# Three transformer layers on eight cores: Pool makes the third layer's attention weights during the second feed-forward, works in pieces, and the transposes of the maxima and the stages' beginnings are reordered

## Chip, cores, metric

One Trainium2 chip, 8 cores, one launch, no exchange between the cores. The time is device microseconds of the slowest core. The engines are called TensorE (PE), VectorE (DVE), ScalarE (ACT), Pool (GpSimd) and SP (SyncE, which here only issues DMAs). All data are float32; TensorE multiplies in a reduced format (fp32r), so products are split, as told below.

## What is computed

The input x is 2 x 1024 x 288 (two batches), with a condition vector of 288 per batch. First x is rotated in a 64-dimensional subspace (QR of P, matrix exponential of a skew matrix made from the condition). Then come three transformer layers with adaptive layer norm, 16 heads of 18:

```python
mod = silu(c) @ w_ada + b_ada            # six vectors: shift, scale, gate, twice
h = modulate(layernorm(x), sh_msa, sc_msa)
q, k, v = split(h @ w_qkv + b_qkv)       # layer 2 also normalises q and k per head
o = softmax(q @ k.T * 18 ** -0.5) @ v
x = x + g_msa * (o @ w_proj + b_proj)
h = modulate(layernorm(x), sh_mlp, sc_mlp)
x = x + g_mlp * (gelu(h @ w1 + b1) @ w2 + b2)
```

The feed-forward of layer 1 is a mixture of four experts of 288 -> 1152 -> 288 with weights from the two best (all four are computed for all tokens); layer 2 uses the exact gelu, layer 3 the tanh form.

## The kernel before

**Layout of the work.** Each core takes one batch and 256 of its tokens as its own; it holds the whole sequence of 1024 tokens, rolled so that its own come first, and computes all three layers for it. Only in the last layer are queries, projection and feed-forward limited to the 256 own tokens. The stages, by the profile: rotation 0 to 136 us, attention 1 to 427, projection and preparation 1 to 475, feed-forward 1 (72 steps: 4 experts x 2 chunks of 512 tokens x 9 tiles of the hidden width) to 751, attention 2 to 1090, projection 2 to 1138, feed-forward 2 (18 steps) to 1204, attention 3 to 1341, projection 3 to 1360, feed-forward 3 (9 steps of 256 tokens) to the end.

**Split products.** Every matrix is held as a high part, rounded to fp32r (WH, XH, W1H, W2H), and a low part, raw minus high (WL, XL, W1L, W2L, gl). The 288 rows are two blocks of 128 and a tail of 32; the tail's high and low parts lie in the quarters of one tile (W8, X8, W18). A product is hi x hi + lo x hi + hi x lo, seven matmuls with the tail. Raw weights come by DMA; then one engine casts, and another (or the same) subtracts. In the feed-forward Pool casts the next expert's weights (L1690 to L1693) and subtracts (low_up, L1447 to L1455: one 128x2304 and two 32x1152; low_down, L1458 to L1461: one 128x2592). For the first expert and for layers 2 and 3 Pool does low_up in the projection stage and low_down at the feed-forward's beginning. For the attention's weights of layers 2 and 3 ScalarE casts (Norm.split, L152) and VectorE subtracts (low_weights, L844 to L854, three thirds: queries, keys, values), both in the attention's opening.

**The feed-forward** (L1625). In a step TensorE makes one up tile (L1772), ScalarE takes the gelu twice (L1710 rounded as high part, L1711 in float32), VectorE subtracts (gl, L1743), and TensorE, two steps later, makes the down product (L1787). After each chunk of 9 steps VectorE takes the result from PSUM (L1725), scales it (L1732) and adds it to x (L1736), one tile of 128 tokens in each of the next four steps; in its queue L1732 and L1736 stand behind the step's gl.

**The attention** (L703). Heads go in four groups (quads); a part is a quad and 512 queries (8 parts in layers 1 and 2; in layer 3 four, of 256 queries). A part has 8 steps, one for each key tile: TensorE makes scores (L1254), ScalarE the exponentials (L957), TensorE weighs the values (L1268). The maximum that is subtracted has to be known before: for every part, TensorE makes score tiles only for the maxima (L1228), VectorE reduces each (L1097), combines the halves (a_top, L1110), TensorE transposes the result (the *turn*, L1231), VectorE negates it (a_mh, L1101), and SP stores it by four DMAs as one more row of the stacked queries (L869), so that the scores come out with the maximum subtracted.

**The order of TensorE's work** is written out by the class Plan (L594): a list for the opening (transposes of x, projections, value tiles, the first part's maxima), one list for each step (the next part's maxima and turn, spread evenly by `shift`, and what stands `beside`), and a closing. All engines walk through the same lists. The turn is the last of maxima(g) (L672):

```python
opening += p[0][0::2] + p[0][1::2] + self.merge(self.maxima(0), values[:6] + p[1][:2]) + values[6:]
...
at = (g - 1) * TPB - ahead + (TPB - lead + ahead) * i // len(seq)
(shift[at] if at >= 0 else opening).append(t)
```

p[n] are the projections of quad n, values the eight value tiles. Keepers (keep_clock, L1165) are matmuls of the identity that nobody reads: 20 at an attention's beginning, 2 behind each transpose. VectorE's order in the opening: normalise (L1062, L1063), low_weights of the queries, the bias rows (L1114 to L1124), then the tasks, with the other low_weights between. Pool's: memsets of qz (L925, the zero-padded queries for the maxima) and kr (L928), then the low parts of queries and keys (L934). SP's, for each quad n (L905): alone(2n) loads qz, maxima(2n-1), rows(n) (stack_free, stack_queries, stack_keys), alone(2n+1), maxima(2n).

## Time and profile before

| | us |
|---|---|
| three runs, median (lowest, highest) | 1385.4 (1384.35, 1450.54) |
| profiled execution | 1387.52 |
| its span (core 5, the slowest) | 1385.8 |
| spans of the cores | 1361.9 to 1385.8 |
| mean granted TensorE clock of core 5 | 0.895 |
| busy TensorE, VectorE, ScalarE, Pool | 1178.0, 826.0, 638.9, 227.1 |

The profile is one execution, taken on the slowest core. The granted clock is the share of full speed that the throttle gave to TensorE (1.0 is 2.4 GHz, 0.5 is 1.2 GHz). In a row of the timeline the bracket tells how long the engine sat idle ahead of the instruction and what released it; "x2" groups neighbours of one form.

### The profile page before, as it was taken

Reading aid. Unit: us, or ns where it says so; the run is one execution under the profiler, and the core shown is the slowest. Engines: PE = TensorE matmul, PEld = TensorE weight load, DVE = VectorE, ACT = ScalarE, POOL = GpSimd, SP = SyncE. Lnnn points to the kernel's source line nnn. Section 1 sums busy time; section 2 is a strip of 40 time slices with the busy share of each in tenths; the row PEclk is TensorE's granted clock in tenths of the full one; section 3 lists DMA queues with packets and bytes.
Section 4 is the critical chain, followed back from the end, with each engine's and each line's share of the span. In section 5 each row is a group of like instructions: output and inputs, shape, how many; then the busy total and the mean of one; then the engine's idle time right before and its main releaser. Section 6 shows DMA issues by size and latency. Waiting matters only on the chain. (4 is left out here: it accounts for less than half of the span.)

```text
span 1385.8 us, 20141 instructions; the slowest of 8 cores (1361.9 to 1385.8 us)
## 1 busy us (share of the span) xinstructions
PE 1178.0 (85%) x7385; PEld 765.7 (55%) x7385; DVE 826.0 (60%) x1993; ACT 638.9 (46%) x1006; POOL 227.1 (16%) x165
## 2 busy tenths in 40 slices
PE   5995889889997789797997788989999759888985
PEld 3453643434434679696987664444533438765444
DVE  6887858676743664747345557766585273545524
ACT  3333446565674233242434525666656424354463
POOL 1000210102002162415001001010100040057012
PEclk9999989999998699898998888989899879898597
DMA  7730111120203222200000020202020310013210
GB/s 173 172 113 1 35 31 45 38 57 5 57 1 112 87 80 83 90 1 0 1 1 1 3 59 5 57 6 57 5 57 1 121 47 22 1 41 82 70 59 9
DMA packets 20934, 65.28 MB, mean 47 GB/s; under 512 B 6952, under 2 KB 11032, under 8 KB 18916
## 3 DMA queue, kind: packets, MB, share of 16 engines
q1 hardware_dynamic: 18208, 59.56, 15.0%
q0 software_dynamic: 2304, 3.54, 1.1%
q8 instruction: 59, 0.97, 0.3%
q10 hardware_dynamic: 324, 0.89, 0.3%
q14 instruction: 39, 0.32, 0.1%
HBM read 42.55 MB, written 0.33 MB: 31 GB/s over the span
## 5 line engine op out<-in xcount | busy, mean ns | idle before, releaser
L1097 DVE TENSOR_REDUCE n_stats<-a_psM 128x1 f32<-128x512 f32 x520 | 330.6, 685 | 124.3 <-PE a_psM L1228 97.2
L957 ACT ACTIVATE a_shared<-a_psS 128x1024 f32<-128x1024 f32 (+1 forms) x320 | 285.6, 940 | 184.6 <-PE a_psS L1254 183.9
L1743 DVE TENSOR_TENSOR g_gl<-g_g,g_gh 128x512 fp32r<-128x512 f32 (+1 forms) x99 | 87.1, 882 | 183.8 <-ACT g_g L1711 183.5
L1228 PE MATMUL a_psM<-a_kh,a_qz 64*128 64x512 f32 x468 | 174.1, 493 | 15.5 <-DVE n_stats L1097 5.0
L1268 PE MATMUL a_psO<-a_shared,a_v 128*32 128x512 f32 (+1 forms) x1280 | 172.5, 614 | 0.8 <-ACT a_shared L957 0.7
L1254 PE MATMUL a_psS<-a_qr,a_kr 55*128 55x512 f32 (+1 forms) x640 | 157.9, 439 | 6.1 <-ACT a_shared L957 3.2
L1228 PEld LDWEIGHTS a_psM<-a_kh,a_qz 64*128 64x128 f32 x468 | 72.3, 196 | 154.8 <-DVE n_stats L1097 121.4
L1254 PEld LDWEIGHTS a_psS<-a_qr,a_kr 55*128 55x128 f32 x640 | 87.1, 208 | 40.2 <-ACT a_shared L957 24.5
L1710 ACT ACTIVATE g_gh<-g_psU,f_b1e 128x512 fp32r<-128x512 f32 (+1 forms) x63 | 41.6, 661 | 119.4 <-PE g_psU L1772 119.3
L1787 PE MATMUL g_psA<-f_W2H,g_gh 128*128 128x288 f32 x234 | 71.6, 306 | 13.3 <-DVE g_gl L1743 8.5
L1787 PE MATMUL g_psA<-f_W2L,g_gh 128*128 128x288 f32 x234 | 71.1, 304 | 0.0
L1787 PE MATMUL g_psA<-f_W2H,g_gl 128*128 128x288 f32 x234 | 70.9, 303 | 0.0
L1710 ACT ACTIVATE g_gh<-g_psU,g_b1e 128x512 fp32r<-128x512 f32 x36 | 24.9, 691 | 85.5 <-PE g_psU L1772 85.5
L1097 DVE TENSOR_REDUCE n_stats<-a_psS 128x1 f32<-128x512 f32 x56 | 35.7, 683 | 39.4 <-PE a_psS L1222 20.3
L1525 PE MATMUL p_ps<-early_wp,room 128*128 128x288 f32 x144 | 47.2, 496 | 11.5 <-DVE early_wp L1443 8.1
L1787 PEld LDWEIGHTS g_psA<-f_W2H,g_gh 128*128 128x128 f32 x234 | 45.9, 196 | 17.3 <-DVE g_gl L1743 15.0
L1772 PE MATMUL g_psU<-f_XH,f_W1H 128*128 128x512 f32 (+1 forms) x126 | 41.2, 411 | 14.1 <-ACTq L1700 14.1
L1787 PE MATMUL g_psA<-g_W2H,g_gh 128*128 128x288 f32 x144 | 44.0, 305 | 10.1 <-DVE g_gl L1743 10.1
L1268 PEld LDWEIGHTS a_psO<-a_shared,a_v 128*32 128x32 f32 x1280 | 26.4, 113 | 45.8 <-issue 33.6
L1165 PE MATMUL a_psO<-ident 128*128 128x128 f32 x192 | 32.9, 334 | 20.1 <-PEq L79 20.1
L1450 POOL TENSOR_TENSOR f_W1L<-f_raw,f_W1H 128x2304 fp32r<-128x2304 f32 x3 | 15.8, 5256 | 197.8 <-ACT f_W L1549 197.8
L1787 PEld LDWEIGHTS g_psA<-f_W2H,g_gl 128*128 128x128 f32 x234 | 45.9, 196 | 2.1
(323 smaller groups left out, 2295.1 us busy)
## 6 DMA issues: line engine op xcount, KB each, us to landing
r_wc<-in_w_cond SPq DMA_DIRECT2D x6, 1741.5 KB
f_raw<-in_w SPq DMA_DIRECT2D x5, 1728.0 KB, 8.6
f_raw<-in_w SPq DMA_DIRECT2D x6, 1296.0 KB, 11.0
room<-in_wqkv SPq DMA_DIRECT2D x3, 2304.0 KB, 9.4
a_qr<-a_qh SPq DMA_DIRECT2D x64, 72.0 KB
a_kr<-a_kh SPq DMA_DIRECT2D x56, 72.0 KB
a_qz<-a_qh SPq DMA_DIRECT2D x64, 36.0 KB
a_qr<-a_ql SPq DMA_DIRECT2D x32, 72.0 KB
```

What stands on the lines that cost most here:

```text
L957: act.activation(probs[kt % 2][:, 2 * pr:2 * pr + 2, :], psS[:, 2 * pr:2 * pr + 2, 0:QW], ACT.Exp, scale=SCALE).then_inc(ex, 1)
L1097: r = dve.tensor_reduce(mx[:, h * TPW + t, c:c + 1], ps, AX, ALU.max)
L1165: pe.matmul(psO[:, 0:P], k["ident"][:, :], k["ident"][:, :], start=True, stop=True)
L1228: r = pe.matmul(ps, qz[n % 2][rows, h % 2, t * P:(t + 1) * P], kh[unit % 2][rows, keys], start=True, stop=True)
L1254: r = pe.matmul(psS[:, h, 0:QW], kr[n % STACKS][rows, h // 2, kt * P:(kt + 1) * P], qr[n % STACKS][rows, h // 2, half * QW:(half + 1) * QW ...
L1268: r = pe.matmul(psO[HP * h:HP * (h + 1), 0:QW], v[:, kt, n * P + HP * h:n * P + HP * (h + 1)], probs[kt % 2][:, h, :], start=(kt == 0), st ...
L1450: pool.tensor_tensor(W1L[:, :, :], ff.raw1[:, 0:2, :], W1H[:, :, :].bitcast(F32), ALU.subtract).then_inc(ff.h_ok, 1)
L1525: r = pe.matmul(ps[:, n % 4, 0:C], o, wpg[:, q, :], start=(q == 0), stop=(q == QUADS - 1))
L1710: act.activation(gh[:, g % GS, :], psU[:, g % GS, 0:ch], func, bias=bias)
L1743: dve.tensor_tensor(gl[:, g % GS, :], g32[:, g % GS, :], gh[:, g % GS, :].bitcast(F32), ALU.subtract).then_inc(glow, 1)
L1772: r = pe.matmul(psU[:, g % GS, 0:ch], lhs, rhs, start=(a == 0), stop=(a == len(terms) - 1))
L1787: r = pe.matmul(psA[:, t, 0:C], lhs[:, h % GS, cols], rhs[e % 2][:, kt, :], start=(kt == 0 and a == 0), stop=(kt == KT - 1 and a == 2))
```

## The change

Five parts. (1) In the second feed-forward Pool makes WH, W8 and WL of the third layer's attention (split_whole: 18 casts and 24 subtractions of 256 columns); ScalarE's casts, VectorE's low_weights and the waits on them go from the third attention, whose tensors are allocated before that feed-forward. (2) Pool's casts and subtractions of the feed-forward weights go in pieces of 288 columns. (3) The turn stands one step later, as the third task of that step's list; in the openings one more value tile stands in front of it. (4) At the attentions' beginnings Pool's memsets wait for VectorE's normalisation (kr in layer 1, qz in layers 1 and 2), layer 2's bias rows go behind the value weights' low parts, its value tiles stand elsewhere, and SP's order for a quad is alone(2n), maxima(2n-1), queries, alone(2n+1), keys, maxima(2n). (5) Other numbers of keepers: 9 (layer 1) or 18 at the start, 5 or 8 ahead of the first projection, 4 ahead of the first var (layer 2 only has it), 14 (layer 2) or 4 ahead of the first maximum.

```diff
+    def split_whole(self, pool, raw, copied, done):
+        cuts = [slice(c, c + 256) for c in range(0, NQKV, 256)]
+        for cols in cuts:
+            for f in range(2):
+                pool.tensor_copy(self.WH[:, f, cols], raw[:, f, cols])
+            r = pool.tensor_copy(self.W8[:, cols], raw[:, 2, cols])
+        r.then_inc(copied, 1)
+        pool.wait_ge(copied, 1)
+        for cols in cuts:
+            for f in range(2):
+                r = pool.tensor_tensor(self.WL[:, f, cols], raw[:, f, cols], self.WH[:, f, cols].bitcast(F32), ALU.subtract)
+        r.then_inc(done, 1)
+        for b in (1, 3):
+            part = slice(HP * b, HP * (b + 1))
+            pool.wait_ge(done, 1 + b // 2)
+            for cols in cuts:
+                r = pool.tensor_tensor(self.W8[part, cols], raw[part, 2, cols], self.W8[part, cols].bitcast(F32), ALU.subtract)
+            r.then_inc(done, 1)
...
+        maxima, turn = self.maxima(0)[:-1], self.maxima(0)[-1:]
         if norm:
-            opening += [("bcen", 0, 0)] + p[0][0:cut:2] + p[0][1:cut:2] + values[0:1] + p[0][cut:cut + 2] + values[1:2] + p[0][cut + 2:]
-            opening += self.merge(self.maxima(0), self.merge(p[1][:cut], values[2:ahead])) + p[1][cut:cut + 2]
+            opening += [("bcen", 0, 0)] + p[0][0:cut:2] + p[0][1:cut:2] + p[0][cut:cut + 2] + values[0:1] + p[0][cut + 2:]
+            opening += self.merge(maxima, self.merge(p[1][:cut], values[1:5])) + values[5:6] + turn + p[1][cut:cut + 2]
         elif self.few:
-            opening += p[0] + p[1] + values[:5] + self.merge(self.maxima(0), p[2] + values[5:6]) + values[6:] + p[3]
+            opening += p[0] + p[1] + values[:5] + self.merge(maxima, p[2] + values[5:6]) + values[6:7] + turn + values[7:] + p[3]
         else:
-            opening += p[0][0::2] + p[0][1::2] + self.merge(self.maxima(0), values[:6] + p[1][:2]) + values[6:]
+            opening += p[0][0::2] + p[0][1::2] + self.merge(maxima, values[:6] + p[1][:2]) + values[6:7] + turn + values[7:]
...
-                (shift[at] if at >= 0 else opening).append(t)
+                if t[0] == "turn":
+                    turns.append((at + 1, t))
+                else:
+                    (shift[at] if at >= 0 else opening).append(t)
+        for at, t in turns:
+            shift[at].insert(min(2, len(shift[at])), t)
...
-                    rows(n)
+                    stack_free(sp, n)
+                    stack_queries(sp, n)
                     alone(2 * n + 1)
+                    stack_keys(sp, n)
...
-            for z in qz:
-                pool.memset(f(z[:, :, :]), 0.0).then_inc(zeros_ok, 1)
             for n in range(QUADS):
+                if n == 0 and prepared:
+                    pool.wait_ge(xn_ok, CPB)
                 for i in (range(STACKS) if n == 0 else ()) if norm else range(n, min(n + 1, STACKS)):
                     pool.memset(f(kr[i][:, :, :]), 1.0).then_inc(ones_ok, 1)
+                if n == 0 and qz:
+                    pool.wait_ge(xn_ok, CPB)
+                    for z in qz:
+                        pool.memset(f(z[:, :, :]), 0.0).then_inc(zeros_ok, 1)
...
-            low_weights(dve, w_lo, 0)
-            bias_rows()
+            if not whole:
+                low_weights(dve, w_lo, 0)
+            if not norm:
+                bias_rows()
...
                 if a == CPB * (FT + 1) + int(norm):
-                    low_weights(dve, wv_lo, 2)
+                    if not whole:
+                        low_weights(dve, wv_lo, 2)
+                    if norm:
+                        bias_rows()
...
+                        if e == 0:
+                            keep_clock(5 if prepared else 8)
...
+                    if n == 0:
+                        keep_clock(4)
                     after(pe, "qk", n, NT - 1)
...
+                    if n == 0 and e == 0:
+                        keep_clock(14 if norm else 4)
...
-            keep_clock(20)
+            keep_clock(9 if prepared else 18)
...
-    pool.tensor_tensor(W1L[:, :, :], ff.raw1[:, 0:2, :], W1H[:, :, :].bitcast(F32), ALU.subtract).then_inc(ff.h_ok, 1)
+    for f in range(2):
+        for cols in CUTS:
+            r = pool.tensor_tensor(W1L[:, f, cols], ff.raw1[:, f, cols], W1H[:, f, cols].bitcast(F32), ALU.subtract)
+    r.then_inc(ff.h_ok, 1)
...
-    pool.tensor_tensor(W2L[:, :, :], ff.raw2[:, :, :], W2H[:, :, :].bitcast(F32), ALU.subtract).then_inc(ff.split, 1)
+    for kt in range(KT):
+        r = pool.tensor_tensor(W2L[:, kt, :], ff.raw2[:, kt, :], W2H[:, kt, :].bitcast(F32), ALU.subtract)
+    r.then_inc(ff.split, 1)
...
+            if following is not None:
+                pool.wait_ge(wqkv_in, 16 * (l + 2))
+                following.split_whole(pool, room[:, 0:FT * NQKV].rearrange("p (f n) -> p f n", f=FT), w_copied, w_split)
```

The two 32-row subtractions of low_up and the casts at L1691 to L1693 are cut in the same way. `whole` is layer 3, `prepared` layer 1, `norm` layer 2; CPB is 2, the chunks of 512 tokens.

## Rows read from the trace of the kernel before

**Rows 1.** The page, busy us (share of the span) and instructions of each engine

```profile
PE 1178.0 (85%) x7385; PEld 765.7 (55%) x7385; DVE 826.0 (60%) x1993; ACT 638.9 (46%) x1006; POOL 227.1 (16%) x165
```

**Rows 2.** Busy time by stretch: us, PE, PEld, DVE, ACT, POOL, granted clock, DMA

```profile
187.00:194.00 7.00, 7.00 (x20) 4.37 (x19) 0.00 (x0) 0.65 (x2) 0.00 (x0) 0.52 0.08 22
547.00:571.00 24.00, 16.21 (x83) 13.86 (x81) 22.80 (x12) 6.35 (x10) 23.12 (x8) 0.89 0.00 1
794.00:799.00 5.00, 0.67 (x10) 0.49 (x3) 0.91 (x2) 3.47 (x6) 4.81 (x4) 0.89 0.12 30
799.00:808.00 9.00, 9.00 (x24) 5.33 (x23) 4.37 (x7) 0.69 (x2) 0.00 (x0) 0.50 0.37 89
```

**Rows 3.** ScalarE's first gelu L1710, 505 to 660: idle before it (us, times); one undisturbed

```profile
  PE g_psU L1772: 107.6, 38
...
579.59 0.69 ACT L1710 ACTIVATE g_gh<-g_psU,g_b1e 128x512 fp32r<-128x512 f32 x1 [11.20 <-PE g_psU L1772]
...
652.68 0.69 ACT L1710 ACTIVATE g_gh<-g_psU,f_b1e 128x512 fp32r<-128x512 f32 x1 [1.95 <-PE g_psU L1772]
```

**Rows 4.** Timeline of Pool and VectorE, 620 to 645 (first feed-forward, an expert's preparation)

```profile
622.42 1.15 POOL L1692 CAST g_W<-f_raw 128x1152 fp32r<-128x1152 f32 x1
623.51 2.82 POOL L1693 CAST g_W2H<-f_raw 128x2592 fp32r<-128x2592 f32 x1
626.29 5.36 POOL L1450 TENSOR_TENSOR g_W1L<-f_raw,g_W1H 128x2304 fp32r<-128x2304 f32 x1
...
622.90 1.21 DVE L1743 TENSOR_TENSOR g_gl<-g_g,g_gh 128x512 fp32r<-128x512 f32 x1 [1.07 <-ACT g_g L1711]
...
626.67 5.29 DVE L1736 TENSOR_TENSOR x<-x,g_tb 128x288 f32<-128x288 f32 x1
...
643.72 0.69 DVE L1743 TENSOR_TENSOR g_gl<-g_g,g_gh 128x512 fp32r<-128x512 f32 x1
...
644.88 0.46 DVE L1736 TENSOR_TENSOR x<-x,g_tb 128x288 f32<-128x288 f32 x1
```

**Rows 5.** Timeline of Pool: its first instruction after the second feed-forward; a small subtraction

```profile
1205.33 1.80 POOL L928 MEMSET a_kr<- 128x2048 f32 x1 [61.57 <-POOLq L79]
...
1240.27 0.75 POOL L934 TENSOR_TENSOR a_ql<-a_t,a_qh 128x256 fp32r<-128x256 f32 x1
```

**Rows 6.** Timeline of VectorE, second projection stage

```profile
1113.71 2.48 DVE L1345 TENSOR_SCALAR p_xn<-x,p_mv,p_rstd 128x288 f32<-128x288 f32 x1
...
1116.51 2.76 DVE L1383 TENSOR_TENSOR f_XL<-p_y,f_XH 128x512 fp32r<-128x512 f32 x1
```

**Rows 7.** Timeline of Pool and TensorE, beginning of the third feed-forward

```profile
1360.72 5.72 POOL L1461 TENSOR_TENSOR f_W2L<-f_raw,f_W2H 128x2592 fp32r<-128x2592 f32 x1 [5.29 <-POOLq L79]
...
1366.77 0.40 PE L1787 MATMUL g_psA<-f_W2H,g_gh 128*128 128x288 f32 x1 [1.46 <-DVE g_gl L1743]
```

**Rows 8.** Timeline of VectorE and TensorE, opening of the third attention

```profile
1214.50 1.21 DVE L849 TENSOR_TENSOR a_WL<-room,n_WH 128x1024 fp32r<-128x1024 f32 x1
1215.75 1.40 DVE L853 TENSOR_TENSOR n_W<-room,n_W 32x512 fp32r<-32x512 f32 x2
...
1221.43 0.80 PE L1159 MATMUL a_psS<-a_XH,n_WH 128*128 128x256 f32 x2 [3.40 <-DVE a_X L1080]
```

**Rows 9.** Timeline of VectorE and TensorE, opening of the first attention

```profile
138.93 1.71 DVE L1062 TENSOR_SCALAR a_v<-x,n_mv,n_rstd 128x288 f32<-128x288 f32 x1
...
141.46 0.42 DVE L1062 TENSOR_SCALAR a_v<-x,n_mv,n_rstd 128x288 f32<-128x288 f32 x1
...
136.60 7.55 PE L1165 MATMUL a_psO<-ident 128*128 128x128 f32 x40 [5.89 <-PEq L79]
```

**Rows 10.** The turn L1231: TensorE's idle time before all 20 (us, times); one in a steady part

```profile
  DVE a_top L1110: 23.0, 19
...
284.43 0.27 PE L1231 MATMUL a_psM<-ident,a_top 128*16 128x128 f32 x1 [1.08 <-DVE a_top L1110]
...
285.05 2.49 SPq L869 DMA_DIRECT2D a_qr<-a_mh  x4
```

More of the change, by code:

```diff
@@ L139, with __init__ @@
 class Norm:
-    def __init__(self, nc, ctx, tag):
+    def __init__(self, nc, ctx, tag, low):
         sb = lambda n, s, dt=F32: ctx.enter_context(nc.sbuf_tensor(tag + n, s, dt))
@@ L146, in __init__ @@
         self.W8 = sb("W8", [P, NQKV], F32R)
+        self.WL = sb("WL", [P, 2, NQKV], F32R) if low else None
         self.stats = sb("stats", [P, TPB, 6])
@@ L649, in __init__ @@
                 (beside[at] if at >= 0 else opening).append(t)
-        shift = [[] for _ in range(self.parts * TPB)]
+        shift, turns = [[] for _ in range(self.parts * TPB)], []
         for g in range(1, self.parts):
@@ L1196, in fill @@
                     if e == 0:
-                        pe.wait_ge(wv_lo, 3)
+                        if not whole:
+                            pe.wait_ge(wv_lo, 3)
                         pe.wait_ge(one_ok, 4)
@@ L1453, in low_up @@
         rows = slice(32 * b, 32 * b + 32)
-        pool.tensor_tensor(W18[rows, :], ff.raw1[rows, 2, :], W18[rows, :].bitcast(F32), ALU.subtract).then_inc(ff.h_ok, 1)
+        for cols in CUTS:
+            r = pool.tensor_tensor(W18[rows, cols], ff.raw1[rows, 2, cols], W18[rows, cols].bitcast(F32), ALU.subtract)
+        r.then_inc(ff.h_ok, 1)
     pool.wait_ge(ff.h_ok, 4 * e + 4)
@@ L1622, in _, with feed_forward @@
                 dve.wait_ge(g_dve, next(done))
-def feed_forward(nc, d, k, l, x, room, wqkv_in, ff, out=None, stored=None):
+def feed_forward(nc, d, k, l, x, room, wqkv_in, ff, following, out, stored):
     moe, n_exp = ff.moe, ff.n_exp
@@ L1690, in _ @@
                 pool.tensor_copy(b1e[p][:, :], b1[:, e, :])
-                pool.tensor_copy(W1H[p][:, :, :], raw1[:, 0:2, :])
-                pool.tensor_copy(W18[p][:, :], raw1[:, 2, :]).then_inc(h_ok, 1)
-                pool.tensor_copy(W2H[p][:, :, :], raw2[:, :, :]).then_inc(ff.h2_ok, 1)
+                for cols in CUTS:
+                    for f in range(2):
+                        pool.tensor_copy(W1H[p][:, f, cols], raw1[:, f, cols])
+                    r = pool.tensor_copy(W18[p][:, cols], raw1[:, 2, cols])
+                r.then_inc(h_ok, 1)
+                for kt in range(KT):
+                    r = pool.tensor_copy(W2H[p][:, kt, :], raw2[:, kt, :])
+                r.then_inc(ff.h2_ok, 1)
                 pool.wait_ge(h_ok, 4 * e + 1)
@@ L1810, in build @@
                     attention(nc, d, k, l, x, room, wqkv_in, oT, early, norm)
+                if l == 1:
+                    last_early = EarlyWeights(nc, ctx, 2, True)
+                    last_norm = Norm(nc, ctx, "n2_", True)
                 ff = FeedTensors(nc, fed, l, early)
                 project_and_prepare(nc, d, k, l, x, oT, ff, early)
-                feed_forward(nc, d, k, l, x, room, wqkv_in, ff, out if l == 2 else None, stored)
+                feed_forward(nc, d, k, l, x, room, wqkv_in, ff, last_norm if l == 1 else None, out if l == 2 else None, stored)
 _OUT = ((OWN, C), "float32")
```

29 lines of the change are left out of this document (17 added, 12 removed).

## The prediction

> **What bounds the kernel now.** I read the page first: TensorE is busy 85% of the span, Pool 16% [rows 1]. Then busy time by stretch: in one stretch of the first feed-forward (mixture of experts) TensorE works only 16.2 of 24 us while Pool works 23.1; in the attentions the granted clock shows stretches at about 0.5 [rows 2]. The reader is to see two losses: holes in TensorE's work beside Pool, and matmuls at 1.2 instead of 2.4 GHz behind waits.
>
> The first loss is sized at ScalarE's first gelu instruction (L1710), one per step. Between 505 and 660 us it waits 107.6 us in 38 times for its matmuls [rows 3]. Undisturbed it waits 1.95; 38 of those are 74.5, so 33.1 us are too much, all of it in five long waits, of which the longest is 11.20. Why, the timeline of Pool and VectorE tells: x + tb (L1736, 0.46 us when free) takes 5.29 us, and ends within 0.4 us of the end of Pool's 5.36 us subtraction (L1450) [rows 4]. The two do not get through together when both take two inputs from SBUF; VectorE's low half gl (L1743) comes late, and TensorE waits for it. The preparations of three experts' weights (1 to 3) do this.
>
> **The change part by part.**
>
> *Pool's work in pieces.* Pool takes 0.75 us for a 128x256 subtraction [rows 5], 5.36 for 128x2304 and 5.72 for 128x2592 [rows 4, 7]: about 2.2 ns an element and 0.18 us an instruction, so 0.80 us for a piece of 288. Eight pieces of low_up make 6.5 us for 5.36, nine of low_down 7.2 for 5.72. Casts of 128x1152 and 128x2592 take 1.15 and 2.82 us [rows 4]: 0.83 ns an element and 0.19 an instruction; 21 pieces cost 9 us for 6.1. Preparing an expert grows from some 23 to 29 us of Pool's own time, and to some 36 with VectorE taking turns, within the 58 us of an expert's 18 steps of 3.23 us: hidden. What matters is how long VectorE is kept out: one piece, if it gets in between two. It does get in between two Pool instructions with no wait between them: gl starts at 622.90 beside a cast that ends at 623.57, and ends at 624.11, while the next cast, begun at 623.51, runs to 626.33 [rows 4]. With 0.8 us at most ahead of each of gl, L1732 and L1736, the three take 0.69 + 0.46 + 0.46 + 2.4 = 4.0 us (L1732 set equal to L1736) of a 3.23 us step, but only on the steps that have all three; their neighbours have slack. I leave 1 us of loss for all three preparations: **-32 us** of 33.1 (bounds -33, and rival A, if VectorE gets in only where Pool waits).
>
> The same lock lies in the three project stages: L1345 (normalisation, 128x288) takes 2.48 us and the low half L1383 2.76 [rows 6], where the former's shape takes 0.42 free (L1062) [rows 9]. Six long L1345 by some 2 us and one L1383 make 14 us in three stages. In pieces up to 0.8 us of each stays, and low_up ends later by 1.6 us and low_down by 1.5. Of that, the last feed-forward's low_down is on the path: the first matmul of the down product starts at 1366.77, just after Pool's 1360.72 + 5.72 [rows 7], so 1.5 come back there and an estimated 1 in the other two. Of the 14 I take a third, as VectorE is not last on all of it: **-4.5 +2.5 = -2** (bounds -9 and +4).
>
> *Pool makes layer 3's weights in the second feed-forward.* Pool lies idle there for 61.57 us [rows 5]. It gets 18 casts of 0.40 and 24 subtractions of 0.75, 25 us, which end some 25 us before the stage does. VectorE's gl (0.69 us of a 3.2 us step) waits one piece at most, beside ScalarE's 1.95 us of idle time per step: **0** (bounds 0 and +3, or rival A).
> In layer 3 ScalarE's splits go, which are not last there, and three low_weights of VectorE, 2.6 us each (1.21 and 1.40) [rows 8]. The projections' first matmul waited 3.40 us for VectorE's X8 [rows 8], behind the first of them: it starts 2.6 us earlier; the keys' second half stood behind the second, another 2.6, of which I take 1.9, since the copies on ScalarE are late next; the third lay beside other work: **-4.5** (bounds -2.6 and -7.9).
>
> *Turns later.* The turn (L1231, which transposes the maxima) stands on TensorE's queue behind VectorE's last combination; the 20 turns lose 23.0 us in 19 waits [rows 10]. Three are in the openings, about 2.1 us each, and in the first layer the clock is then 0.52 from 187 to 194 [rows 2], two value tiles at half rate. With one more value tile in front the wait is covered. Per opening 2 us, and for the clock 3.5 in layer 1 (7 us at half rate) and, set by the same pattern, 4 and 2 in the others, of which I take half: **-6 -5 = -11** (bounds -6, -16).
> The 16 steady ones wait 1.08 us each [rows 10], 16.7 in all. One step later they find their operand ready. But mh (L1101), SP's four row stores and their landing also come up to one step (2.7 us) later, and the next part's scores wait for these rows. In the steady part shown, the turn is at 284.43 and the stores are issued from 285.05 to 287.54 [rows 10]; the scores that need them are due two steps of 2.7 us after the turn, at 289.8; with a landing of an estimated 1.5 us (two stores' time) the slack is below 1 us. So in layer 1 and half of layer 2 I let the stall move from the turn to the scores, and give 7 of 16.7: **-7** (bounds +5, where a missed landing costs more than the turn did, and -16.7).
>
> *Order at the beginnings.* Pool's memsets move behind VectorE's normalisation: in layer 1 L1062 takes 1.71 us once where 0.42 is free [rows 9], and two others 0.9; 2.2 us, and one of the same kind in layer 2, 1.2. They now lie beside low_weights, and no row shows a memset beside a VectorE instruction with two inputs: between nothing and the 3.9 us of the memsets, I take 1, since L1062, which slowed, slowed by a part of a memset only. The Trainium skill ("SBUF — State Buffer", section "Who interferes with whom") says that a VectorE instruction with two SBUF inputs collides with a Pool instruction that reads SBUF, not with one that only writes it. By that sentence alone it would be 0; no row here shows it.
> In layer 2 the bias rows (an estimated 2 us of VectorE) go behind the first projection's inputs, so that it comes 2 us earlier. There TensorE works 0.67 of 5 us, waiting for stacked queries, and then 9 us at 0.50 [rows 2]; two stretches like it stand before (8 us at 0.60, 9 at 0.66). At full clock the three would give 4.5 + 3.2 + 3.0 = 10.7. The new keepers (dummy matmuls; 20 take 7.55 us at a stage's beginning [rows 9], so 0.2 at full clock to 0.4 each) go ahead of the first projection (8), of var (4) and of the maxima (14): mostly in idle time, up to 3 us where the operand is ready. I count two thirds of the clock: -7. Nine keepers for 20 at layer 1's beginning end 4 us earlier, of which VectorE's own chain lets 2 through. SP's order lets qz's loads go ahead of the keys' rows: -1.
> **-2.2 -1.2 +1 -2 -7 -2 -1 = -14.4** (bounds -4, -22).
>
> *Clock of the steady parts.* Fewer waits may raise it in the steps too; nothing here says how much: **0** (bounds 0, -6).
>
> Sum: -32 -2 +0 -4.5 -11 -7 -14.4 = -71; the openings' items overlap (a wait that one removes is the room in which another works), which I set at +4: -67. The profiled execution took 1387.5 us (span 1385.8), 2 us above the median of 1385.4; 1387.5 - 67 = **1320 us**.
>
> **The rivals.**
> *A. Pool's pieces run as one.* If VectorE gets in only where Pool waits on a semaphore, the groups of a preparation are 9 us of casts, then 6.5, 3.2, 3.2 and 7.2, 29 us, where the subtractions before made 17. Beyond the slack that is an estimated 6 us more for each of three: +18 instead of -32. The 25 us of new work in the second feed-forward block gl: +15. The project stages lose 10 more, low_down's length 3. With -33 from the rest: 1387.5 + 46 - 33 = **1400 us**, slower than before. It decides where VectorE's turn comes after a group, not after a piece. Against it: gl at 622.90 [rows 4]. The Trainium skill ("GPSIMD Engine Reference", section 2.1 "Instruction dispatch") has each Pool core take instructions from the queue by itself, so a core could begin the next before all have ended one; that is what this rival needs, and the row at 622.90 speaks against it.
> *B. The openings don't keep the clock.* The keepers are too few or in the wrong place, and the turns' stalls all move to the scores. For it: 16 turns with under 1 us of slack, and waits on DMA that no new order shortens. Of -32.4 for turns and order only -14 stay: **1338 us**.
> *C. All comes through.* The steady turns give 16.7, the project stages 5 more and layer 3's clock 2: 17 on top, **1303 us**. Against it: that same slack.
> *D. The change doesn't do what it says:* Pool's split comes too late for layer 3, whose projections then wait as before: +4.5, inside the range.
>
> **How the numbers follow.** Forecast 0.60 (by itself 1308 to 1332, with D), C 0.14, B 0.18, A 0.08. The range leaves out A and the far ends of C and B: **1296 to 1348**. A measurement of this kernel tells about 2% (28 us) from no change; below 1358 is faster: forecast, C and B, **0.92**. A lies within 2% for the most: same **0.06**, slower **0.02**.
>
> **What would show it.** Right: in the first feed-forward L1710 never waits over 4 us and L1736 never runs over 1.4. Pool's split ends before the second feed-forward does, and layer 3 has no L849. L1231 waits less than 5 us in all, and stalls behind it show on the scores (L1254), released by the stored rows. The clock in the openings stays above 0.8. Wrong: gl or L1736 of 3 us and more beside a row of Pool's pieces (A); new waits of 1 us and more for the stored rows at most parts' beginnings, or openings at 0.5 as before (B).

## The result and the profile after

The changed kernel takes 1314.0 us (median of four runs, 1311.71 to 1317.85). Against the kernel before, the ratio is 0.9491, 95% interval 0.9452 to 0.9531: 5.1% faster. The profiled execution took 1314.57 us with a span of 1312.8 on its slowest core; before it was 1387.52 and 1385.8, so 73.0 us are gone between the two profiles, where 67 were forecast. In some executions one die's cores are granted a lower clock than the other's and the time is longer; ratios, and the times given below, are of the executions without that. The page of the kernel after, first the span, then busy time by engine and the granted clock in 40 slices [rows 1 has the busy time before]:

```profile
span 1312.8 us, 20471 instructions; the slowest of 8 cores (1300.3 to 1312.8 us)
...
PE 1147.6 (87%) x7449; PEld 750.2 (57%) x7449; DVE 780.8 (59%) x1984; ACT 632.3 (48%) x1000; POOL 297.6 (23%) x387
...
PEclk9999899999998699999998889899899779897967
```

Pool works 70 us more, some 27 of them on the third layer's weights, and only the last feed-forward waits longer for it (below). VectorE is busy 45 us less: some 8 are the three low_weights that Pool took over [rows 8], most of the rest was time in which its instructions stood beside Pool's [rows 4, 6].

The slowest core is not the same core from run to run, and core 5 of the profile before was 14 us over its median core. So the stages are compared by medians: for each of the eight cores the start of the first TensorE instruction of every stage is read from the trace, and the table has the median over the cores of each stage's length. "Open" is an attention up to its first scores, "steady" from there to the first matmul of the projection stage, "proj" the projection and preparation, "FF" the feed-forward.

| median core, us | whole span | open 1 | steady 1 | proj 1 | FF 1 | open 2 | steady 2 | proj 2 | FF 2 | open 3 | steady 3 | proj 3 | FF 3 |
|---|---|---|---|---|---|---|---|---|---|---|---|---|---|
| before | 1371.5 | 57.0 | 230.1 | 47.8 | 278.2 | 78.1 | 262.0 | 41.4 | 67.0 | 65.6 | 63.5 | 19.1 | 24.7 |
| after | 1303.5 | 52.3 | 223.2 | 46.7 | 244.2 | 70.6 | 261.4 | 37.9 | 67.4 | 58.2 | 61.2 | 17.3 | 28.5 |
| after_again | 1305.5 | 52.2 | 223.9 | 45.8 | 244.4 | 69.6 | 261.0 | 37.5 | 67.3 | 58.2 | 61.5 | 17.4 | 27.7 |
| pieces_alone | 1334.5 | 55.9 | 231.0 | 46.0 | 243.9 | 78.2 | 264.4 | 37.9 | 67.3 | 65.7 | 63.6 | 17.3 | 27.7 |
| whole_pool | 1346.0 | 52.4 | 224.1 | 48.2 | 277.4 | 71.7 | 262.3 | 41.6 | 67.0 | 58.1 | 62.3 | 18.8 | 24.7 |
| pieces_double | 1313.4 | 52.5 | 223.1 | 47.7 | 250.0 | 70.8 | 261.4 | 39.5 | 67.1 | 57.8 | 62.1 | 19.0 | 25.2 |
| turns_back | 1318.8 | 53.2 | 226.6 | 45.5 | 244.3 | 72.5 | 261.8 | 37.9 | 67.4 | 61.0 | 63.2 | 17.4 | 28.6 |
| sp_back | 1324.5 | 52.5 | 239.0 | 46.5 | 244.1 | 70.6 | 265.2 | 37.6 | 67.4 | 58.1 | 61.3 | 17.4 | 27.7 |
| order_back | 1329.1 | 54.3 | 239.2 | 45.5 | 244.1 | 74.5 | 265.8 | 37.7 | 67.3 | 58.5 | 61.0 | 17.3 | 27.7 |
| keepers_back | 1310.8 | 53.3 | 224.6 | 46.0 | 244.2 | 73.2 | 261.1 | 37.8 | 67.4 | 60.1 | 62.0 | 17.4 | 28.1 |
| no_split | 1310.4 | 52.2 | 223.3 | 46.2 | 244.1 | 70.3 | 261.6 | 37.7 | 67.4 | 62.0 | 62.6 | 17.4 | 27.8 |
| split_wide | 1304.8 | 52.2 | 223.9 | 45.5 | 244.0 | 70.4 | 261.2 | 38.0 | 67.5 | 58.1 | 61.5 | 17.3 | 27.7 |
| counted_down | 1301.5 | 52.4 | 224.3 | 46.1 | 244.1 | 70.0 | 260.9 | 37.5 | 67.4 | 58.1 | 62.4 | 17.4 | 23.6 |
| counted_again | 1301.7 | 52.5 | 224.2 | 45.6 | 244.0 | 70.3 | 260.8 | 38.0 | 67.3 | 58.2 | 62.5 | 17.4 | 23.7 |

The changed kernel ran twice (after, after_again): its stages agree within 1.1 us and its whole spans within 2.0, and that is the measure for the table. From before to after: the first feed-forward -34.0, the three openings -19.6, the three steady parts -9.8, the three projection stages -6.4, the last feed-forward +3.8, the second +0.4; together -65.6. (Medians of stages need not add up to the median of the spans, which fell by 68.0.)

In the first feed-forward ScalarE's first gelu (L1776, L1710 before) waits 71 times, by the view of that line over the whole stage, first before, then after:

```profile
  PE g_psU L1772: 176.7, 71
```

```profile
  PE g_psU L1838: 144.7, 71
```

That is 32.0 us less waiting. Both sums hold one wait of 7.02 us at the stage's very beginning, which the change does not touch. Of the others the longest is 11.20 us before and 2.82 after, where 1.96 is normal: some 34 us were too much before, and some 2 are left. The timeline after, VectorE and then Pool beside it (compare [rows 4]):

```profile
535.13 1.07 DVE L1798 SCALAR_TENSOR_TENSOR g_tb<-g_tb,g_cwe,f_gate 128x288 f32<-128x288 f32 x1
536.23 0.95 DVE L1802 TENSOR_TENSOR x<-x,g_tb 128x288 f32<-128x288 f32 x1
...
537.85 1.33 DVE L1809 TENSOR_TENSOR g_gl<-g_g,g_gh 128x512 fp32r<-128x512 f32 x1
...
533.84 8.00 POOL L1503 TENSOR_TENSOR f_W1L<-f_raw,f_W1H 128x288 fp32r<-128x288 f32 x8
541.92 9.68 POOL L1509 TENSOR_TENSOR f_W<-f_raw,f_W 32x288 fp32r<-32x288 f32 x8
551.68 8.25 POOL L1518 TENSOR_TENSOR f_W2L<-f_raw,f_W2H 128x288 fp32r<-128x288 f32 x9
```

The sum L1802 takes 0.95 us beside Pool's pieces where it took 5.29, and 0.46 when free. Pool pays for it: nine pieces of low_down (L1518) take 8.25 us here, and 6.88 at the beginning of the second feed-forward, where VectorE has no sums to make:

```profile
1073.62 6.88 POOL L1518 TENSOR_TENSOR f_W2L<-f_raw,f_W2H 128x288 fp32r<-128x288 f32 x9 [12.18 <-POOLq L79]
```

The eight subtractions of 32 rows take 9.68 us, where two whole ones took 5.76; the gelu's waits above show no cost of that.

The last feed-forward got longer. Timeline of Pool and TensorE at its beginning, then busy time by stretch (us, PE, PEld, DVE, ACT, POOL, granted clock, DMA):

```profile
1284.02 7.39 POOL L1518 TENSOR_TENSOR f_W2L<-f_raw,f_W2H 128x288 fp32r<-128x288 f32 x9 [1.14 <-POOLq L79]
...
1291.51 0.58 PE L1853 MATMUL g_psA<-f_W2H,g_gh 128*128 128x288 f32 x1 [2.36 <-DVE g_gl L1809]
```

```profile
1284.00:1292.00 8.00, 5.30 (x23) 5.07 (x24) 1.82 (x3) 3.69 (x7) 7.39 (x9) 0.50 0.00 0
1292.00:1297.00 5.00, 5.00 (x25) 5.00 (x24) 0.43 (x1) 0.84 (x2) 0.00 (x0) 0.52 0.00 0
```

The row names gl as what released the down product, but all three gl had ended by 1290.8; Pool's nine pieces end at 1291.41, 0.1 us ahead of it. TensorE began the stage at half its clock, and behind this wait it goes on so until 1297. Before, after the same beginning with a shorter wait [rows 7], it was at full clock 6 us into the stage:

```profile
1367.00:1372.00 5.00, 5.00 (x42) 5.00 (x42) 1.24 (x4) 1.81 (x5) 0.00 (x0) 1.00 0.01 3
```

### The profile page after: what moved, and what is told of

It is laid out like the page before. It is cut to its first block and busy times, and to the rows that moved or that the text cites. A ratio compares the mean times of both kernels' runs of the same rounds, so it can differ in the third digit from the quotient of the medians.

```text
span 1312.8 us, 20471 instructions; the slowest of 8 cores (1300.3 to 1312.8 us)
## 1 busy us (share of the span) xinstructions
PE 1147.6 (87%) x7449; PEld 750.2 (57%) x7449; DVE 780.8 (59%) x1984; ACT 632.3 (48%) x1000; POOL 297.6 (23%) x387
## 3 DMA queue, kind: packets, MB, share of 16 engines
q1 hardware_dynamic: 18208, 59.56, 16.7%
## 5 line engine op out<-in xcount | busy, mean ns | idle before, releaser
L1276 PE MATMUL a_psM<-a_kh,a_qz 64*128 64x512 f32 x470 | 168.3, 479 | 19.6 <-DVE n_stats L1132 11.0
L1809 DVE TENSOR_TENSOR g_gl<-g_g,g_gh 128x512 fp32r<-128x512 f32 (+1 forms) x99 | 77.1, 780 | 181.4 <-ACT g_g L1777 181.2
L1302 PE MATMUL a_psS<-a_qr,a_kr 55*128 55x512 f32 (+1 forms) x640 | 152.8, 429 | 10.2 <-DMA a_qr<-a_mh 5.7
L1276 PEld LDWEIGHTS a_psM<-a_kh,a_qz 64*128 64x128 f32 x470 | 69.2, 190 | 153.9 <-DVE n_stats L1132 120.4
L1302 PEld LDWEIGHTS a_psS<-a_qr,a_kr 55*128 55x128 f32 x640 | 85.1, 205 | 44.2 <-ACT a_shared L990 23.7
L1776 ACT ACTIVATE g_gh<-g_psU,f_b1e 128x512 fp32r<-128x512 f32 (+1 forms) x63 | 41.5, 659 | 105.7 <-PE g_psU L1838 105.5
L1853 PE MATMUL g_psA<-f_W2H,g_gh 128*128 128x288 f32 x234 | 70.4, 301 | 3.3 <-DVE g_gl L1809 2.4
L957 POOL MEMSET a_kr<- 128x2048 f32 x8 | 14.4, 1813 | 250.5 <-DVE a_v L1098 132.3
L1853 PE MATMUL g_psA<-f_W2H,g_gl 128*128 128x288 f32 x234 | 69.6, 298 | 0.0
L1503 POOL TENSOR_TENSOR f_W1L<-f_raw,f_W1H 128x288 fp32r<-128x288 f32 x24 | 21.0, 910 | 196.7 <-ACT f_W L1607 196.7
L1776 ACT ACTIVATE g_gh<-g_psU,g_b1e 128x512 fp32r<-128x512 f32 x36 | 24.8, 690 | 71.4 <-PE g_psU L1838 71.4
L1205 PE MATMUL a_psO<-ident 128*128 128x128 f32 x256 | 40.4, 316 | 20.5 <-PEq L79 20.5
L967 POOL TENSOR_TENSOR a_ql<-a_sq,a_qh 128x512 fp32r<-128x512 f32 x8 | 10.1, 1284 | 195.7 <-ACT a_sq L1050 195.7
L1132 DVE TENSOR_REDUCE n_stats<-a_psS 128x1 f32<-128x512 f32 x54 | 34.3, 683 | 32.6 <-PE a_psS L1270 20.0
L1205 PEld LDWEIGHTS a_psO<-ident 128*128 128x128 f32 x256 | 37.9, 230 | 22.0 <-issue 21.8
```

What stands on the lines that cost most here:

```text
L1132: r = dve.tensor_reduce(mx[:, h * TPW + t, c:c + 1], ps, AX, ALU.max)
L1205: pe.matmul(psO[:, 0:P], k["ident"][:, :], k["ident"][:, :], start=True, stop=True)
L1276: r = pe.matmul(ps, qz[n % 2][rows, h % 2, t * P:(t + 1) * P], kh[unit % 2][rows, keys], start=True, stop=True)
L1302: r = pe.matmul(psS[:, h, 0:QW], kr[n % STACKS][rows, h // 2, kt * P:(kt + 1) * P], qr[n % STACKS][rows, h // 2, half * QW:(half + 1) * QW ...
L1503: r = pool.tensor_tensor(W1L[:, f, cols], ff.raw1[:, f, cols], W1H[:, f, cols].bitcast(F32), ALU.subtract)
L1776: act.activation(gh[:, g % GS, :], psU[:, g % GS, 0:ch], func, bias=bias)
```

## The experiments

### Pool's pieces: alone, undone, twice as wide

```diff
 # pieces_alone: the kernel before, with only the cuts of Pool's casts, low_up and low_down
+    for f in range(2):
+        for cols in CUTS:
+            r = pool.tensor_tensor(W1L[:, f, cols], ff.raw1[:, f, cols], W1H[:, f, cols].bitcast(F32), ALU.subtract)
...
 # whole_pool: the changed kernel, the same cuts undone (split_whole keeps its pieces)
 # pieces_double: the changed kernel, 576 columns
-CUTS = [slice(c, c + C) for c in range(0, FF, C)]
+CUTS = [slice(c, c + 2 * C) for c in range(0, FF, 2 * C)]
...
-    for kt in range(KT):
-        r = pool.tensor_tensor(W2L[:, kt, :], ...
+    for kt in range(0, KT, 2):
+        r = pool.tensor_tensor(W2L[:, kt:min(kt + 2, KT), :], ...
```

> The kernel before with Pool's feed-forward work in pieces and nothing else. Theory: -32 in the first feed-forward, -2 to -4 in the project stages, +2 to +4 in the last feed-forward: about 1353 us, so nearly half of the whole gain. If the pieces count as one group (rival A of the prediction): 1385 to 1420 us.

> The changed kernel with Pool's casts and subtractions of the feed-forward weights in whole instructions again (layer 3's attention weights still in pieces). If VectorE is kept out for the length of one Pool instruction: the first feed-forward takes some 32 us more (244.6 to about 276), L1802 shows instructions of 5 us beside Pool's, the project stages some 3 to 5 us more together, the last feed-forward 1.5 to 3 us less, for Pool's last subtraction takes 5.7 us for 7.4; about 1346 us. If the first feed-forward's gain came from something else (order, clock): 1312 to 1320 us.

> The changed kernel with pieces twice as wide in low_up, low_down and the casts of the up weights (576 columns: 1.42 us a subtraction where 288 take 0.80). If VectorE waits for one piece: L1802 and gl beside Pool take up to 1.4 us more than free, not 0.6, and the first feed-forward grows by 3 to 18 us over 244.2, to 247 - 262. If VectorE gets in only by luck or at Pool's semaphore waits, the width does not matter: 244 as now, or 277 as with whole instructions.

Measured: pieces_alone 1340.91 us, ratio 0.9728 (0.9707 to 0.9750), and FF 1 at 243.9; whole_pool 1354.23, ratio 0.9815 (0.9768 to 0.9862), FF 1 at 277.4; pieces_double 1333.28, ratio 0.9639 (0.9569 to 0.9708), FF 1 at 250.0. In whole_pool the projection stages return 6.7 us too, more than the 3 to 5 expected. The whole time of pieces_double is 19 us over the changed kernel's, its median core 9.9: two of its cores took 265 and 266 us in FF 1, and why is open. The line x + tb in FF 1, shortest/median/longest in ns, with pieces of 288 (the changed kernel), of 576, and whole:

```profile
L1802 DVE TENSOR_TENSOR x<-x,g_tb x32: 457/459/957, 498.7 to 701.4; 128x288 f32<-128x288 f32 x32
```

```profile
L1802 DVE TENSOR_TENSOR x<-x,g_tb x28: 457/459/1586, 500.8 to 704.8; 128x288 f32<-128x288 f32 x28
```

```profile
L1790 DVE TENSOR_TENSOR x<-x,g_tb x32: 457/458/5843, 508.5 to 737.9; 128x288 f32<-128x288 f32 x32
```

The longest grows with the width of Pool's instruction: 0.50 us over the free time, 1.13, 5.39. VectorE gets in after each piece, and it need not wait for a semaphore of Pool's; the rival of groups is out, by the width and by pieces_alone, which wins 34.3 us in FF 1 alone where that rival had 18 lost. Twice the width costs FF 1 5.8 us, at the low end of the 3 to 18 expected. It also shows the other side: FF 3 is 25.2 instead of 28.5 (Pool's five pieces take 6.45 us there, nine took 7.39), and proj 3 is 1.7 longer. Neither width is best everywhere.

### The turns, and SP's order behind them

```diff
 # turns_back: the changed kernel, turns at the end of maxima again
-                if t[0] == "turn":
-                    turns.append((at + 1, t))
-                else:
-                    (shift[at] if at >= 0 else opening).append(t)
-        for at, t in turns:
-            shift[at].insert(min(2, len(shift[at])), t)
+                (shift[at] if at >= 0 else opening).append(t)
...
 # sp_back: the changed kernel, SP's order of before
-                    stack_free(sp, n)
-                    stack_queries(sp, n)
+                    rows(n)
                     alone(2 * n + 1)
-                    stack_keys(sp, n)
...
 # order_back: sp_back, and Pool's memsets first, the bias rows and layer 2's value tiles where they were
```

> The changed kernel with the turns at their old places, in the steps and in the openings. Theory (turns pay by waits and by the clock behind them): the steady parts return their 8.1, 3.6 and 2.8 us and the openings about 6: +20, 1335 us, and TensorE waits about 23 us for a_top again. Rival (the stall had only moved to the scores, and the steady parts won by the other edits): +6 at most, 1314 to 1321 us, and the waits of L1302 for the stored rows fall from 5.7 us to 0.

> The changed kernel with the old order at the beginnings: Pool's memsets first, layer 2's bias rows before its transposes, its value tiles where they were, SP's rows in one piece; keepers, turns, pieces and Pool's split as changed. Theory: L1062's place shows 0.9 to 1.7 us again beside the memsets (first opening +2.2, second +1.2), the second opening +2 by the bias rows, qz's wait +1.5: +6, about 1320 us. Rival (VectorE's chain is not last in the openings once the keepers are there): within 2 us of 1314.

> The changed kernel with SP's old order alone (for a quad: queries and keys, then qz of its second part); the turns later, as changed. With the whole order of the beginnings undone the first steady part had grown by 16 us (223.2 to 239.2) and not by the 1.5 expected, with three waits for qz of 9.5 us in all. If that is the later turn, behind which SP's queue brings 20 us of rows ahead of qz: the first steady part is 236 to 241 us here too, about 1330 us in all. Rival (memsets or bias rows did it): 223 to 226, 1314 to 1318 us.

turns_back: 1329.15 us, ratio 0.9633 (0.9592 to 0.9674). The steady parts return 3.4, 0.4 and 2.0 us, the openings 0.9, 1.9 and 2.8: 11.4 in all (the whole span of the median core 15.3), between the theory (20) and the rival (6 at most). Of the theory the waits came back; of the rival, the scores' waits for the stored rows went to 0. A part of the steady gain stayed; sp_back, below, bears on that. TensorE's idle time ahead of the turns (us, times), after and in turns_back [rows 10]:

```profile
  DVE a_top L1145: 6.5, 14
```

```profile
  DVE a_top L1140: 23.6, 20
```

And what TensorE waits for in layer 1's first scores and steady part after the change (us in total, times, longest):

```profile
PE a_psS L1302 <- DMA a_qr<-a_mh: 3.7, 3, 2.0
```

So the waits for a_top come down by 17 us, from 23.6 to 6.5, and 5.7 us (3.7 here, 2.0 in layer 2) come up at the scores, for the stored rows: the move that was forecast for most of the parts happens in four places. More comes up at a third place, which neither theory nor rival named. The maxima (L1271, L1276) wait longer for VectorE's reductions (n_stats); first in turns_back, layers 1 and 2, then with the later turns:

```profile
PE a_psM L1274 <- DVE a_top L1140: 7.6, 7, 1.1
PE a_psM L1271 <- DVE n_stats L1127: 1.4, 4, 0.5
...
PE a_psM L1274 <- DVE a_top L1140: 9.6, 8, 2.0
PE a_psM L1271 <- DVE n_stats L1127: 3.3, 3, 1.5
```

```profile
PE a_psM L1279 <- DVE a_top L1145: 2.1, 6, 0.4
PE a_psM L1276 <- DVE n_stats L1132: 3.9, 10, 0.4
...
PE a_psM L1279 <- DVE a_top L1145: 1.7, 5, 0.4
PE a_psM L1276 <- DVE n_stats L1132: 7.1, 12, 1.8
```

In these stretches (layer 2's holds its opening's turn) the turns wait 13.4 us less, the maxima 6.3 us more, and the scores 4.3 us more (5.7 less 1.4 at layer 1's very first scores). So 10.6 of the 13.4 us only moved.

order_back was the surprise. It was expected to cost 6 us; it takes 1351.69 (1334.7 in the profiled execution, which the table shows), ratio 0.9727 (0.9623 to 0.9831), the first steady part 239.2 us instead of 223.2, which is 9 us longer than before the change. sp_back undoes SP's part alone: 1330.08 us, ratio 0.9635 (0.9553 to 0.9718), and the first steady part at 239.0. The memsets and bias rows are only in the openings: +2.0, +3.9, +0.3 in order_back, against +0.2, 0, -0.1 in sp_back. Waits in the first steady part of sp_back, and its busy time and clock (columns as above), then the same stretch of the changed kernel:

```profile
PE a_psM L1274 <- DMA a_qz<-a_qh: 8.2, 3, 3.0
```

```profile
189.00:428.00 239.00, 211.79 (x1384) 92.90 (x1385) 148.63 (x250) 142.24 (x157) 15.43 (x11) 0.93 0.13 30
```

```profile
189.00:411.00 222.00, 203.38 (x1380) 89.64 (x1379) 147.98 (x249) 140.74 (x156) 15.45 (x11) 0.97 0.14 32
```

SP's queue in sp_back, the stores behind a turn and the loads of qz that come next but for the rows of a quad:

```profile
278.97 2.48 SPq L896 DMA_DIRECT2D a_qr<-a_mh  x4
...
299.48 2.93 SPq L909 DMA_DIRECT2D a_qz<-a_qh  x4
```

The stores of mh wait for the turn; behind them stand 18 us of the quad's rows, and only then qz for its second part. With a later turn the whole queue is later, and the maxima wait for qz three times: 8.2 us of waits. The other 8.4 us are TensorE's own work, 211.79 for 203.38 us with as many instructions, for the clock is lower (0.93 to 0.97). It falls right behind these waits: two of them end at 303.9 and 369.3, and then

```profile
305.00:311.00 6.00, 5.85 (x25) 2.12 (x25) 4.00 (x8) 2.64 (x3) 0.00 (x0) 0.50 0.02 4
370.00:376.00 6.00, 5.91 (x24) 2.22 (x26) 4.00 (x8) 2.61 (x3) 0.00 (x0) 0.50 0.03 7
```

The four combinations of the two edits, first steady part: both old 230.1 and 231.0 (before, pieces_alone); SP's order alone 226.6 (turns_back); later turns alone 239.0; both 223.2. Later turns lose 8 us without the order and win 3.4 with it. (The two kernels with both old lack the keepers and the other edits as well, so the 8 us are not the turns' alone; the 15.8 us between 239.0 and 223.2 are SP's order alone, with later turns.)

### Keepers

```diff
-                        if e == 0:
-                            keep_clock(5 if prepared else 8)
...
-                    if n == 0:
-                        keep_clock(4)
...
-                    if n == 0 and e == 0:
-                        keep_clock(14 if norm else 4)
...
-            keep_clock(9 if prepared else 18)
+            keep_clock(20)
```

> The changed kernel with the keepers of before (20 at an attention's beginning, none ahead of the first projection, var and maxima); order and turns as changed. Theory (keepers hold the clock): the second opening returns most of its 7.5 us, stretches at 0.5 to 0.6 ahead of and in the first maxima are back, the first opening some 2 to 3 us later by the 22 records more at its start; in all +7 to +10, about 1322 us. Rival (they cost what they give): within 3 us of 1314, with the clock lower and fewer records.

Measured: 1323.69 us, ratio 0.9582 (0.9497 to 0.9666), an interval that overlaps that of the changed kernel; by the table the openings return 1.0, 2.6 and 1.9 us, 5.5 in all, under the theory's 7 to 10 and over the rival's 3. Busy time and clock ahead of the first maximum of layer 2 and behind it, in keepers_back and then in the changed kernel:

```profile
742.00:748.00 6.00, 1.69 (x58) 1.45 (x47) 2.02 (x3) 4.68 (x8) 4.91 (x4) 0.91 0.11 27
748.00:754.00 6.00, 6.00 (x16) 3.47 (x16) 2.88 (x5) 0.60 (x1) 0.03 (x1) 0.52 0.33 79
```

```profile
738.00:743.00 5.00, 5.00 (x96) 4.76 (x88) 2.29 (x4) 4.92 (x8) 3.51 (x3) 1.00 0.11 25
743.00:752.00 9.00, 8.12 (x36) 5.09 (x36) 6.26 (x10) 1.95 (x4) 1.46 (x2) 1.00 0.33 75
```

Without the new keepers TensorE works 1.7 of 6 us, waiting for a DMA, and the 6 us after that run at 1.2 GHz (0.52); with them it works through, and the next 9 us are at 2.4 (1.00). That is [rows 2] again and what the theory said, though of the second opening's 7.5 us only a third hangs on it.

### Layer 3's weights

```diff
 # no_split: made by ScalarE and VectorE in the third opening again
-    prepared, whole = l == 0, l == 2
+    prepared, whole = l == 0, False
...
 # split_wide: one instruction of 1536 columns for six
-        cuts = [slice(c, c + 256) for c in range(0, NQKV, 256)]
+        cuts = [slice(0, NQKV)]
```

> The changed kernel without Pool's split of layer 3's attention weights: ScalarE casts and VectorE subtracts in the third opening again. Theory: the third opening takes 4.5 to 8 us more (57.7 to 62 - 66), the second feed-forward 0 to 0.5 less: 1319 to 1322 us. Rival (the opening's gain is turn and keepers, and VectorE's subtractions lie beside waits): 1313 to 1316 us. If the pieces had cost the second feed-forward anything, it would be over 1 us shorter.

> The changed kernel with split_whole in instructions of all 1536 columns instead of 256 (2.15 ns an element: some 3.5 us for each of the 4 subtractions). If the pieces are what keeps this work free: gl waits up to 3.5 us beside them, TensorE's slack of 2 to 4 us in a step is eaten, and the second feed-forward takes 2 to 8 us more than 67.4. If the slack covers even these: 67 to 68 us, and the pieces bought nothing here.

no_split: 1316.62 us, ratio 0.9559 (0.9511 to 0.9607), below the 1319 to 1322 expected; its interval overlaps that of the changed kernel, so the whole time alone does not settle it. The stages do: the third opening is 62.0 for 58.2, 3.8 us, and FF 2 is 67.4 either way. The steady part behind it is 62.6 for 61.2, which counted_down and counted_again show too (62.4, 62.5) with nothing changed there, so these 1.4 us are not shown to come from the split. The low parts are back on VectorE's path ahead of its first X8, as in [rows 8]:

```profile
1150.31 1.22 DVE L876 TENSOR_TENSOR a_WL<-room,n_WH 128x1024 fp32r<-128x1024 f32 x1
```

split_wide went against my theory. Its 1536-column subtractions keep gl waiting (timeline of VectorE and Pool in FF 2):

```profile
1102.88 3.03 DVE L1809 TENSOR_TENSOR g_gl<-g_g,g_gh 128x512 fp32r<-128x512 f32 x1 [2.44 <-ACT g_g L1777]
1106.12 7.61 DVE L1809 TENSOR_TENSOR g_gl<-g_g,g_gh 128x512 fp32r<-128x512 f32 x2 [0.20 <-ACT g_g L1777]
...
1101.85 7.42 POOL L170 TENSOR_TENSOR n_WL<-room,n_WH 128x1536 fp32r<-128x1536 f32 x2
```

and yet FF 2 takes 67.5 us for 67.4. What TensorE waits for gl in that stage (us in total, times, longest):

```profile
PE g_psA L1853 <- DVE g_gl L1809: 0.3, 1, 0.3
```

So TensorE's two steps of lead cover gl of 3.0 to 4.0 us, some 3 us late, where gl is VectorE's only work in the step. The pieces of split_whole bought nothing here. (1324.18 us, ratio 0.9547, 0.9486 to 0.9608. Two of its eight cores had 255.5 us in FF 1, ahead of anything that the edit touches; the other six had 244. Two cores of after_again had 255 us there as well, at a granted clock of 0.90 where the others had 0.98.)

### The last feed-forward

```diff
-        r = pool.tensor_tensor(W2L[:, kt, :], ...)
-    r.then_inc(ff.split, 1)
+        pool.tensor_tensor(W2L[:, kt, :], ...).then_inc(ff.split, 1)
...
-                    sp.wait_ge(split, e)
+                    sp.wait_ge(split, KT * e)
...
-                    if m == 0:
-                        pe.wait_ge(split, e + 1)
+                    if c == 0:
+                        pe.wait_ge(split, KT * e + kt + 1)
```

> The changed kernel with a count for every piece of low_down: TensorE's down product waits for the one piece that it reads and not for all nine. Theory (the last feed-forward lost 3.8 us because its first down product waits for Pool's 7.4 us): it comes back from 28.5 to 25 us or less, the other two gain up to 2 us each: 1307 to 1311 us. Rival (it was gl, late beside Pool's pieces, or the clock of a stage that begins with Pool's work): 28 us as now.

> The changed kernel once more, as the measure for the next run on the same chip: 1311 to 1318 us, last feed-forward 28.5 us.

> The changed kernel with low_down counted piece by piece, once more beside the changed kernel on one chip. Theory: the last feed-forward 23.6 us for 28.5, the others the same: 4 to 5 us less than the changed kernel. Rival (the time goes to the slowest core by other ways and 5 us of one stage don't show): within 1 us.

FF 3 comes down to 23.6 and 23.7 us, from 28.5 and 27.7, and below the 24.7 of before. Busy time and clock at the beginning of FF 3 in counted_again:

```profile
1283.00:1291.00 8.00, 7.85 (x44) 7.78 (x45) 2.01 (x4) 4.54 (x9) 7.28 (x9) 0.67 0.00 0
1291.00:1296.00 5.00, 5.00 (x43) 5.00 (x42) 1.49 (x4) 2.53 (x6) 0.00 (x0) 1.00 0.02 5
```

The first down product no longer waits for Pool, TensorE works 7.85 of 8 us instead of 5.30, and the clock is back at 1.00 where it stayed at 0.52. So of the 4 to 5 us some 2.4 were the wait (the row at 1291.51) and the rest the half clock, which goes on 5 us longer behind it. The other two feed-forwards gain nothing (244.0, 67.3). Whether it beats the changed kernel in time stays open: counted_down 1312.9 us, ratio 0.9506 (0.9409 to 0.9602); on one chip counted_again 1312.97, ratio 0.9476 (0.9422 to 0.9529), beside after_again 1314.71, ratio 0.9482 (0.9440 to 0.9523). The median core is 3.8 us better, but the slowest core decides and scatters by more (counted_again from 1308.77 to 1320.37, after_again from 1313.08 to 1318.29). No version here is shown to beat the changed kernel.

## Why the prediction came out, step by step

The total was near (1320 for 1314.0, within the range), and the largest term came out by its mechanism; that the rest sums up so well is in part luck, for four terms are off in size, with errors that cancel, and two mechanisms were missed: what stands behind the turn on SP's queue, and that a later turn makes the maxima wait.

**Pieces, -32 and -2.** Right in mechanism and size: -34.0 in FF 1 by the table, confirmed from both sides by pieces_alone (-34.3) and whole_pool (+33.2). In the projection stages -6.4, with +0.4 and +3.8 in the other feed-forwards: -2.2. The parts of that sum were mis-sized: the projection stages gave 6.4 where 4.5 was taken, and the last feed-forward lost 3.8 where 1.5 was. The step that failed there is "so 1.5 come back there": it counted Pool's longer work and not the half clock, which goes on for 5 us behind the wait; counted_down gives both back. Two slips in the working change nothing: 38 waits of 1.95 us are 74.1 and not 74.5, and 0.83 ns an element with 0.19 us an instruction makes 2.34 us of the cast that took 2.82.

**Layer 3's weights, 0 and -4.5.** Right: FF 2 67.4 with and without, 3.8 us in the third opening. But of the reason, that gl waits for one piece at most, split_wide shows that the pieces aren't needed: the slack holds a gl that is some 3 us late.

**Turns in the openings, -11.** Too much: 5.6 by turns_back. The three waits went from 2.0 - 2.2 us to 0.4 each, 5.1 us, and 1.4 came up at layer 1's first scores, for the stored rows: 3.7 us net. The term that was too large is the clock behind the waits: of the 5 us taken for it, about 2 are left.

**Steady turns, -7.** The three steady parts gave 9.8, of which turns_back returns 5.8. The rest was not separated: with old turns the first part is 3.5 to 4.4 us shorter than in the kernels of old turns and old order, which lack the new keepers too. That a stall would move to the scores was right in kind; it comes to 5.7 us with the one at layer 1's first scores. That the maxima would wait 6.3 us more for VectorE was not foreseen, and it is as large: this is the second missed mechanism. So the size came out near for a reason that the forecast had only in half.

**Order, -14.4.** The keepers were -9 in it and measure 5.5; memsets, bias rows and value tiles were -4.4 and measure 6.1 (order_back less sp_back, openings). SP's order was "-1": this is the first missed mechanism. The prediction named mh, its stores and the scores as what a later turn delays, and not what stands behind the turn on SP's queue, qz's loads for the part after; the order that it priced at 1 us is what keeps the later turn from losing 16 us in layer 1 and 4 in layer 2. Had the change left it out, the forecast for the steady turns would have been wrong in sign: the three steady parts of sp_back are 6.5 to 9.9 us longer than in pieces_alone and before, beyond its own bound of +5. That the order was in the change is luck as far as this forecast goes.

**The memset beside two inputs, +1.** It costs nothing: VectorE and Pool in the first opening after,

```profile
141.12 1.21 DVE L876 TENSOR_TENSOR a_WL<-room,n_WH 128x1024 fp32r<-128x1024 f32 x1
...
141.26 1.80 POOL L957 MEMSET a_kr<- 128x2048 f32 x1 [132.28 <-DVE a_v L1098]
```

1.21 us as when free [rows 8]. With this the trace agrees with the Trainium skill ("SBUF — State Buffer", section "Who interferes with whom"): a Pool instruction that only writes does not hold up a VectorE instruction with two SBUF inputs.

**Clock of the steady parts, 0.** Not separated for the change itself. In sp_back half of the 16 us is clock, so there the clock follows waits in the steps too.

**Overlap, +4, and the total.** By the table the openings gave 19.6, where the forecast's opening items (4.5, 11 and 14.4 less SP's 1) less the overlap were 24.9. The openings fell short by 5; FF 1, the steady parts and the projections gave some 6 more, and the last feed-forward took 2 of it, so by stages 65.6 us came of the 67. The profiles themselves differ by 73.0, for the profile before was of a core 14 us over its median core, the one after 9.

**The rivals.** A is out (pieces_alone, pieces_double): VectorE gets in between Pool's instructions. The Trainium skill ("GPSIMD Engine Reference", section 2.1 "Instruction dispatch") states that each Pool core begins the next instruction as soon as its own share of one is done; no run here shows single cores, and VectorE got in all the same. B's mechanism is there in part: openings not fully at 1.00, and four new waits for the stored rows. C's 16.7 us from the turns did not come. Of the signs named ahead: L1710's wait in a steady step is 2.82 us at the most and L1736 0.96, as said; L1231 waits 6.5 us where under 5 was said. Nor did the clock of the openings stay above 0.8: the second opening's first 11 us and 17 us further on (busy time and clock, columns as above) show

```profile
703.70:715.00 11.30, 11.30 (x76) 11.30 (x77) 11.09 (x37) 10.05 (x15) 5.32 (x4) 0.73 0.02 2
723.00:740.00 17.00, 16.37 (x190) 13.81 (x189) 7.04 (x13) 7.02 (x14) 0.51 (x1) 0.80 0.01 2
```

## What to carry to other kernels

Where two engines hold each other up for whole instructions, as Pool's subtractions and VectorE's sums do here, cut the instructions of the one that has time to spare, so that the other waits for a piece; but count the pieces for whoever reads them, as a consumer that waits for the last of nine pays for the longer sum. Before moving a wait later on one queue, list what is queued behind it on the others, DMA queues above all: the same move lost some 8 us or won 3.4, by the order behind it. And look where the wait will turn up again: of 13.4 us of turn waits in two layers 10.6 came back at the maxima and the scores. A wait can cost as much again in the clock behind it (8.2 and 8.4 us in sp_back) or less (the openings' turns: 3.7 us net of waits, 5.6 in all), so a wait is priced by the granted clock of the stretch that follows.
